# x fetched once, and four transposes of the probabilities in place of two

### What does this kernel compute?

```python
Wh = h @ W
Whc = Wh.reshape(B, C, k, Fd)                      # k = 64
e = leaky(jnp.squeeze(Whc @ a, -1), ALPHA)
blocks = adj.reshape(B, C, k, C, k)[:, idx, :, idx, :]
blocks = jnp.transpose(blocks, (1, 0, 2, 3))
scores = jax.nn.softmax(blocks * e[..., :, None], axis=-1)
out = jnp.einsum('bcij,bcjf->bcif', scores, Whc)
y = leaky(out @ W1 + b1, MLP_ALPHA)
y = leaky(y @ W2 + b2, MLP_ALPHA)
y = y @ W3 + b3
z = layernorm(y + out) * ln_g + ln_b
result = layernorm(x + z)
```

### What was edited?

x is fetched once, in natural order, into a ring of sixteen buffers, eight groups ahead; the factors, the product and the residual read the same buffer. adj comes in the order that goes with it: partition half t of tile s holds block 2s + t. The probabilities are therefore transposed tile by tile, four transposes with 128 x 64 in and 64 x 128 out in place of two of 128 x 128, and both copies to pT read partitions 0 to 63.

```diff
@@ -63,10 +63,7 @@
         b3_rest, b3_rest2 = sb("b3_rest", [P, F]), sb("b3_rest2", [P, F])
         b3_rows = sb("b3_rows", [P, F], bf16)
 
-
-
-        xt = [sb(f"x{i}", [P, TG, F]) for i in range(RING)]
-        xe = [sb(f"xe{i}", [P, TG, F]) for i in range(RING)]
+        xt = [sb(f"x{i}", [P, TG, F]) for i in range(2 * RING)]
         at = [sb(f"adj{i}", [P, TG, BLK]) for i in range(RING)]
         e_junk = sb("e_junk", [P, TG, F])
         e_low = [sb(f"e_low{i}", [P, TG]) for i in range(2)]
@@ -113,8 +110,7 @@
         step, bias_step = sem("step"), sem("bias_step")
         W3_summed, b3_summed, W3_mean_made, b3_mean_made = (
             sem(n) for n in ("W3_summed", "b3_summed", "W3_mean_made", "b3_mean_made"))
-        x_loaded = [sem(f"x_loaded{i}") for i in range(RING)]
-        xe_loaded = [sem(f"xe_loaded{i}") for i in range(RING)]
+        x_loaded = [sem(f"x_loaded{i}") for i in range(2 * RING)]
         adj_loaded = [sem(f"adj_loaded{i}") for i in range(RING)]
         stored = [sem(f"stored{i}") for i in range(RING)]
         e_summed, e_lowered, e_made = sem("e_summed"), sem("e_lowered"), sem("e_made")
@@ -136,14 +132,10 @@
         def rows_of(flat, g):
             return bass.AP(tensor=flat.tensor, offset=g * (ROWS * F), ap=[[F, P], [P * F, TG], [1, F]])
 
-        def half_rows_of(g, t):
-            return bass.AP(tensor=x_flat.tensor, offset=(g * ROWS + t * (ROWS // 2)) * F,
-                           ap=[[F, BLK], [BLK * F, TG], [1, F]])
-
         def blocks_of(g, t):
             step = BLK * (N + 1)
-            return bass.AP(tensor=adj.tensor, offset=(g // GPB) * (N * N) + ((g % GPB) * BG + TG * t) * step,
-                           ap=[[N, BLK], [step, TG], [1, BLK]])
+            return bass.AP(tensor=adj.tensor, offset=(g // GPB) * (N * N) + ((g % GPB) * BG + t) * step,
+                           ap=[[N, BLK], [2 * step, TG], [1, BLK]])
 
         def wide(v):
             return v[:, :].rearrange("p (s o) -> p s o", o=1).broadcast_to([P, TG, BLK])
@@ -157,13 +149,6 @@
 
         @block.sync
         def _(sync):
-            def load_xe(g):
-                if real(g):
-                    wait(sync, e_summed, g - RING)
-                    for t in range(2):
-                        sync.dma_start(xe[g % RING][BLK * t:BLK * t + BLK, :, :],
-                                       half_rows_of(g, t)).then_inc(xe_loaded[g % RING], 16)
-
             def load_adj(g):
                 if real(g):
                     wait(sync, scaled, g - RING)
@@ -173,9 +158,9 @@
 
             def load_x(g):
                 if real(g):
-                    wait(sync, sx_done, g - RING)
-                    wait(sync, u_made, g - RING)
-                    sync.dma_start(xt[g % RING][:, :, :], rows_of(x_flat, g)).then_inc(x_loaded[g % RING], 16)
+                    wait(sync, sx_done, g - 2 * RING)
+                    wait(sync, u_made, g - 2 * RING)
+                    sync.dma_start(xt[g % len(xt)][:, :, :], rows_of(x_flat, g)).then_inc(x_loaded[g % len(xt)], 16)
 
             def store(g):
                 if real(g):
@@ -186,9 +171,8 @@
             sync.dma_start(W_sb[:, :], W[:, :]).then_inc(wa_loaded, 16)
             for n in range(-RING, LAST + 1):
                 store(n - 5)
-                load_xe(n + 8)
+                load_x(n + 8)
                 load_adj(n + 8)
-                load_x(n + 6)
             for k in range(RING):
                 sync.wait_ge(stored[k], 16 * (GROUPS // RING))
 
@@ -227,7 +211,7 @@
             def residual(g):
                 if real(g):
                     wait_dma(pool, x_loaded, g)
-                    pool.tensor_tensor(u[g % 4][:, :, :], xt[g % RING][:, :, :], each_tile(b_bc),
+                    pool.tensor_tensor(u[g % 4][:, :, :], xt[g % len(xt)][:, :, :], each_tile(b_bc),
                                        ALU.add).then_inc(u_made, 1)
 
             def normalised(g):
@@ -297,9 +281,9 @@
 
             def e_sums(g, tiles):
                 if real(g):
-                    wait_dma(dve, xe_loaded, g, 2)
+                    wait_dma(dve, x_loaded, g)
                     for s in tiles:
-                        last = V.tensor_tensor_reduce(out=e_junk[:, s, :], in0=xe[g % RING][:, s, :], in1=wa_ps,
+                        last = V.tensor_tensor_reduce(out=e_junk[:, s, :], in0=xt[g % len(xt)][:, s, :], in1=wa_ps,
                                                       scale=1.0, scalar=0.0, op0=ALU.mult, op1=ALU.add,
                                                       accum_out=e_ps[g % 2][:, s:s + 1])
                     if TG - 1 in tiles:
@@ -467,8 +451,8 @@
                     for k in range(2):
                         half = slice(BLK * k, BLK * k + BLK)
                         last = S.activation(
-                            pT[g % 2][half, :, k, :].rearrange("p (t h) i -> p t h i", h=2),
-                            pt_ps[half, 0:2 * P].rearrange("p (h t i) -> p t h i", h=2, t=2), ACT.Copy)
+                            pT[g % 2][half, :, k, :],
+                            pt_ps[0:BLK, :].rearrange("p (s t i) -> p s t i", s=TG, t=2)[:, :, k, :], ACT.Copy)
                     last.then_inc(pT_made, 1)
 
             def sx_copy(g):
@@ -561,10 +545,8 @@
             def turn(g):
                 if real(g):
                     wait(pe, prob_made, g)
-                    for h in range(2):
-                        last = T.transpose(pt_ps[:, h * P:(h + 1) * P],
-                                           prob[g % 2][:, 2 * h:2 * h + 2, :].rearrange("p t j -> p (t j)"),
-                                           ident[:, :])
+                    for s in range(TG):
+                        last = T.transpose(pt_ps[0:BLK, s * P:(s + 1) * P], prob[g % 2][:, s, :], ident[:, :])
                     last.then_inc(transposed, 1)
 
             def attend(g):
@@ -572,7 +554,7 @@
                     wait_dma(pe, x_loaded, g)
                     wait(pe, pT_made, g)
                     for s in range(TG):
-                        last = T.matmul(sx_ps[:, s * P:(s + 1) * P], xt[g % RING][:, s, :],
+                        last = T.matmul(sx_ps[:, s * P:(s + 1) * P], xt[g % len(xt)][:, s, :],
                                         pT[g % 2][:, s, :, :].rearrange("p t i -> p (t i)"), start=True, stop=True)
                     last.then_inc(sx_done, 1)
 
```

### What does the profiler show before the change?

One profiled execution on the slowest core, in us unless ns is written; L12 is line 12 of the kernel. 1 busy time (PEld: TensorE's weight loads), 2 busy tenths in 40 slices (PEclk: granted clock), 3 DMA queues, 4 the chain that ended last, 5 costly groups with the idle time before them and its releaser, 6 DMA issues.

```text
span 197.2 us, 4454 instructions
## 1 busy us (share of the span) xinstructions
PE 171.1 (87%) x1013; PEld 123.7 (63%) x1013; DVE 174.2 (88%) x1032; ACT 162.6 (82%) x587; POOL 142.9 (72%) x243
## 2 busy tenths in 40 slices
PE   2758999999999999999999999999999999999400
PEld 1325777667776667766776667766667667777200
DVE  1754589999999999999999999999999999987871
ACT  0624888999999999999999999999999999999621
POOL 4268646788888888888888888888888888876222
PEclk9999999999999999999999999999999999999955
DMA  4697766777798766666666665666631121121113
GB/s 122 149 239 207 200 190 173 222 179 216 199 257 230 199 178 173 171 177 174 170 167 173 186 183 157 178 173 188 174 105 55 53 60 46 31 81 58 55 53 106
DMA packets 70074, 30.11 MB, mean 153 GB/s; under 512 B 20000, under 2 KB 70048, under 8 KB 70048
## 3 DMA queue, kind: packets, MB, share of 16 engines
q1 hardware_dynamic: 68752, 29.44, 54.0%
q10 hardware_dynamic: 1296, 0.40, 1.0%
HBM read 21.43 MB, written 8.39 MB: 151 GB/s over the span
## 4 chain that ended last, share of the span: by engine, by line
DVE 62%; issue 12%; POOL 10%; ACT 8%; SPq 2%; DMA 2%; PE 2%; DVEq 1%; ACTq 0%; POOLq 0%
DVE z_ps L383 13%; DVE stats L399 11%; DVE e_junk L302 10%; DVE r L393 8%; DVE own_ps L406 5%; POOL o L238 4%; DVE own_ps L302 4%; ACT y L516 3%; ACT lnv L508 3%; DMA adj<-in_adj 2%; DVE own_ps L356 2%; DVE var L344 2%; DVE own_ps L363 2%; POOL u L230 1%; SPq L164 1%
## 5 line engine op out<-in xcount | busy, mean ns | idle before, releaser
L238 POOL TENSOR_SCALAR o<-r,rstd,nmr 128x128 f32<-128x128 f32 x96 | 41.9, 451 | 9.7 <-DVE nmr L376 9.7
L575 PEld LDWEIGHTS sx_ps<-pT,x 128*128 128x128 f32 x256 | 31.6, 191 | 18.1 <-issue 18.0
L600 PE MATMUL z_ps<-W3c,y 128*128 128x128 f32 x256 | 37.0, 288 | 6.1 <-ACT y L488 6.0
L230 POOL TENSOR_TENSOR u<-x,b_bc 128x512 f32<-128x512 f32 x32 | 40.9, 1277 | 0.0
L594 PEld LDWEIGHTS z_ps<-Wc,sx 128*128 128x128 f32 x256 | 33.6, 192 | 11.1 <-issue 10.3
L600 PEld LDWEIGHTS z_ps<-W3c,y 128*128 128x128 f32 x256 | 31.0, 191 | 12.7 <-ACT y L488 12.4
L383 DVE SCALAR_TENSOR_TENSOR z_ps<-z_ps,rstd,g_bc 128x128 f32<-128x128 f32 x128 | 36.3, 352 | 1.2
L211 POOL TENSOR_TENSOR prob<-prob,probinv 128x256 f32<-128x256 f32 x32 | 19.6, 613 | 24.0 <-DVE probinv L333 24.0
L302 DVE CUSTOM_DVE_ANT_0 e_junk<-xe,own_ps 128x128 f32<-128x128 f32 x128 | 33.5, 302 | 1.9 <-DMA xe<-in_x 1.9
L496 ACT ACTIVATE sq_junk<-z_ps 128x128 f32<-128x128 f32 x128 | 33.7, 278 | 1.6 <-PE z_ps L600 1.4
L575 PE MATMUL sx_ps<-pT,x 128*128 128x128 f32 x256 | 33.8, 275 | 0.9 <-ACT pT L469 0.9
(11 more groups left out here) (66 smaller groups left out, 251.0 us busy)
## 6 DMA issues: line engine op xcount, KB each, us to landing
xe<-in_x SPq DMA_DIRECT2D x64, 128.0 KB, 3.1
x<-in_x SPq DMA_DIRECT2D x32, 256.0 KB, 3.4
out<-o SPq DMA_DIRECT2D x32, 256.0 KB, 2.3
adj<-in_adj SPq DMA_DIRECT2D x64, 64.0 KB, 2.7
W_sb<-in_L_gnn_W ACTq DMA_DIRECT2D x3, 64.0 KB, 2.8
W_sb<-in_L_gnn_W SPq DMA_DIRECT2D x1, 64.0 KB, 2.4
b_bc<-in_L_gnn_b ACTq DMA_DIRECT2D x1, 64.0 KB, 3.7
b_bc<-in_L_gnn_ln_b ACTq DMA_DIRECT2D x1, 64.0 KB, 4.1
```

The lines of the kernel that those rows point to most:

```text
L230: pool.tensor_tensor(u[g % 4][:, :, :], xt[g % RING][:, :, :], each_tile(b_bc), ALU.add).then_inc(u_made, 1)
L238: last = pool.tensor_scalar(o[g % RING][:, s, :], r[g % 4][:, s, :], rstd[(g + 1) % 4][:, 1, s:s + 1], nmr[g % 4][:, s:s + 1], op0=ALU.mul ...
L575: last = T.matmul(sx_ps[:, s * P:(s + 1) * P], xt[g % RING][:, s, :], pT[g % 2][:, s, :, :].rearrange("p t i -> p (t i)"), start=True, sto ...
L600: last = T.matmul(z_ps[g % 3][:, s, :], y2[g % 2][:, s * P:(s + 1) * P], W3c[:, :], start=False, stop=s == TG - 1)
```

### How long did it take before?

| what | before |
|---|---|
| median of three runs | 199.11 us (198.85 to 199.28) |
| the profiled execution's own time | 199.04 us |
| its span | 197.2 us |
| VectorE (DVE) busy | 174.2 us, 88% |
| TensorE (PE) busy | 171.1 us, 87% |
| ScalarE (ACT) busy | 162.6 us, 82% |
| GpSimd (POOL) busy | 142.9 us, 72% |
| granted TensorE clock, mean | 0.975 |
| HBM read, written | 21.43 MB, 8.39 MB |
| chain of waits, share of VectorE | 62% |
| transfers xe<-in_x | 64 of 128 KB, 3.1 us to landing |
| transfers x<-in_x | 32 of 256 KB, 3.4 us to landing |
| transfers adj<-in_adj | 64 of 64 KB, 2.7 us to landing |

### What was predicted before the run?

The prediction took VectorE to bound the steady part, with TensorE and ScalarE close behind. Its terms, -1.0 + 0.3 + 0.3, gave -0.4 us, taken to -0.6 us for earlier loads and lighter DMA traffic: 198.5 us, range 197.5 to 199.8 us.

### Did it help?

Run time stayed within half a per cent, up by 0.43%.

| what | before | after |
|---|---|---|
| median | 199.06 us (12 runs) | 199.81 us (12 runs) |
| ratio | 1 | 1.0043, 95% interval 1.0025 to 1.0061 |
| profiled execution's own time | 199.04 us | 199.64 us |
| its span | 197.2 us | 197.8 us |

The change makes the kernel slower by 0.43%, 0.75 us between the medians. On another chip the changed kernel took 200.44 us against 199.79 us, ratio 1.0027 (1.0007 to 1.0046). The ratios are estimates of their own and differ a little from the quotient of the two medians (here 1.0038).

What follows compares the result with a forecast made beforehand.

Steps and rivals of the forecast that it cites:

- What bounds the middle: Steady part: VectorE, busy 19.86 us in 20, sets 5.3 us a group; idle time on TensorE and ScalarE absorbs 0.22 us more.
- The 0.3 us that it allowed for a tie: Steady part: the delay reaching ScalarE's first activation is taken up there, a tie put at 0.01 us a group.
- Its way to slower: Steady part: 0.22 us overruns both slacks by 0.05 us or more a group, +1.5 against -0.8 us: 199.8 us; slower 0.20.
- What the transposes cost outside the middle: Ramp and end: the longer transposes on TensorE give back 0.2 us in the ramp and about 0.1 us at the end.
- The gain at the start: Start: with x in one issue a group, the second group's adj is issued 1.3 us sooner, counted as 1.0 us gained.
- The further 0.2 us: Somewhat earlier loads of x and lighter DMA traffic, taking the total from -0.4 us to -0.6 us.

### Why was the prediction wrong?

The prediction was 198.5 us, 0.6 us less than the kernel before; the changed kernel took 199.81 us, 0.75 us more.

**What bounds the middle: right.** It said that VectorE sets 5.3 us a group, that four transposes in place of two add 0.22 us to TensorE, and that 0.21 us of idle time on TensorE and 0.24 us on ScalarE take that up. Measured: 0.21 us added, and 25 passes of VectorE in the middle in 132.19 us after the change and 132.39 to 132.40 us in the four other profiles with four transposes, against 132.38 to 132.45 us in the three with two. The 0.3 us that it allowed for a tie is nil. Its way to slower was that the slack in the middle would be overrun, and it gave 199.8 us; that the kernel took 199.81 us is a coincidence, as the middle didn't lengthen.

**What the transposes cost outside the middle: right in kind, too small.** It allowed 0.2 us in the ramp and 0.1 us at the end. They cost 0.21 to 0.23 us from GpSimd's first work on the second group's scores to VectorE's first rstd (the scale factor of the norm), 0.13 us from there to the second rstd, and 0.16 to 0.20 us in the last six passes: 0.5 us, in every kernel that has them. With x fetched once and the four transposes put back to two, the ramp's second interval and the last passes took 5.38 and 28.85 us again, as before. In those stretches TensorE, not VectorE, sets the pace: in the ramp the chain of waits stays on TensorE from 18.0 to 29.2 us, through three rounds of transposes, where before the chain left it at 22.4 us; near the end VectorE is busy for 4.02 us of 5, ScalarE waits 0.16 and 0.20 us for TensorE, and TensorE's rounds are 5.20 us apart where they were 5.09 and 5.10 us.

**The gain at the start: this is the step that failed.** It said that x in one issue a group brings the second group's adj 1.3 us sooner, of which 1.0 us would reach the scores, the bytes ahead of it being the same. The issues did come 1.5 us sooner (3.69 against 5.22 us), but the scores began at 10.95 us, and at 11.21 us in a second profile, against 10.64 us. So the term of -1.0 us was nothing or a loss. The landing followed how fast the DMA engines worked off what was queued, and not the issue. From 3 to 9 us they moved 208, 133 and 147 GB/s before the change and 235, 177 and 117 GB/s after it, in steps of 2 us: 8% more bytes in all, for issues 1.5 us sooner, and a slump at the end, while three loads that each read one row of 512 B 128 times were under way on ScalarE's queue. With all later loads of x and adj held back until 7.24 us, the adj issued by 4.95 us still let the scores start only at 11.05 us. With two of the row loads in the changed kernel moved to a later time the engines moved 184 GB/s from 7 to 9 us, SyncE's queue 0.35 MB in place of 0.13 MB, the scores started at 10.23 us, and the kernel took 199.02 us against 199.73 us for the kernel before on that chip. In the kernel before the same move gave 198.87 us against 199.79 us, with scores at 10.57 us; so without the rows in the way the scores of the changed kernel began 0.34 us sooner, in one profile of each, and with the rows in the way no sooner. "The bytes ahead of it are the same, so I count 1.0 us" was the wrong inference: the same bytes ahead, worked off at a rate that the issue doesn't set, mean the same landing. The further 0.2 us that it took off for earlier loads of x and lighter DMA traffic had no row behind it and didn't come: in the middle the DMA engines' share fell from 0.63 to 0.45, and the passes kept their length in all profiles but the first.

The Trainium skill, in "DMA: Bandwidth & Descriptors", section "Queues, rings and completion order", says that each DMA engine takes packets in turn from every queue that has work for it. The runs agree with this as far as they show it: from 7 to 9 us of the changed kernel both queues moved data (0.11 MB on ScalarE's, 0.13 MB on SyncE's), and SyncE's moved 0.35 MB when two of ScalarE's loads were issued later.

**The cause of the outcome.** The main cause is the 0.5 us that the two added transposes of each group cost in the ramp and at the end, where TensorE is the chain, with the gain at the start that should have paid for it missing. The spans of the profiles of the kernel before and of the changed one differ by 0.6 us: +0.31 us to the scores of the second group, +0.34 us in the ramp, -0.24 us in the middle and +0.16 us in the last passes; the -0.24 us was in no other pair of profiles. With the transposes alone changed and x still fetched twice the kernel took 200.21 us against 199.73 us, ratio 1.0018 (1.0000 to 1.0036).

**What stays open.** Whether fetching once costs something at the start, beside bringing no gain. By the medians and the lengths of the later stages the scores of the second group begin 0.5 us later than before on one chip and 0.2 us later on another; among executions with a mean granted clock of 0.973 or more the changed kernel took 1.0 us more than the kernel before on the latter (200.44 against 199.44 us), of which the transposes explain 0.5 us. But single profiles scatter: the scores began at 11.57 us in the kernel with the transposes alone changed, whose loads are those of before in size and place in the order, and at 10.64 us in the one profile of the kernel before. That kernel also reads the blocks of adj and the first copy of x in the new order; that this order costs time isn't excluded by the profiles, though by the medians its scores began no later (11.3 against 11.4 us). The kernel with x fetched once and two transposes measured 1.0032 (1.0007 to 1.0057), so some loss is likely, and part of it was TensorE's clock: at a mean of 0.973 or more it was 0.27 us over the kernel before (199.76 against 199.49 us). Nor was it tried why the row loads go slowly: that each reads one row many times is one reading, that they share the engines with another queue is another. The second alone, by bytes, is too little: 0.09 MB fewer on ScalarE's queue went with 0.22 MB more on SyncE's. The runs don't tell more.

### What carries over to other kernels?

Before you count on an earlier issue, look at the rate at which the DMA engines move data between issue and landing. If they are busy, or crawl at half the rate they show a few microseconds later, the landing won't follow the issue, and a load of small use now (here the bias rows of the norm, issued at 4.3 us and first used at 18.5 us) may be what to move. And price an addition to an engine with a little slack by stage: 0.21 us a group was free in the 25 passes where another engine set the pace, and cost 0.5 us in the few at either end where that engine was the chain.

### What did the runs show of the hardware?

- Moving the issue of two loads of one row each (64 KB written, 512 B read 128 times) from 4.7 and 5.3 us to 10.2 and 10.6 us took 0.9 us off the kernel before, 198.87 against 199.79 us, ratio 0.9945 (0.9920 to 0.9970): as much as the change under study moved, or more. Among executions at a mean granted clock of 0.973 or more it was 0.6 us.
- From 7 to 9 us that move took 0.10 MB off ScalarE's queue (0.12 to 0.02 MB) and put 0.22 MB onto SyncE's (0.17 to 0.39 MB).
- An execution's time goes with its mean granted clock though no other thing is changed: of 35 executions of the kernel before on one chip, 20 had a mean below 0.973 and took 199.93 us in the median, 15 had more and took 199.49 us.
- The start repeats badly: the changed kernel's second scores began at 10.95 and 11.21 us in two profiles, and anywhere from 10.64 to 11.66 us over five kernels with the rows early, while the length of each later stage agreed within some hundredths of a microsecond between kernels of one kind in all but two places (15.72 us in one ramp, by the clock, and 132.19 us for the 25 passes of the first profile after the change, where the others had 132.38 to 132.45 us).
- With the fetch alone changed, TensorE's granted clock fell to 0.50 in the ramp of the profiled execution, from 16 to 19 us, after TensorE had been busy for 0.53, 0.44, 0.43 and 0.67 of successive microseconds. The Trainium skill, in "TensorE: Matmul & The Clock Gate", section "Part 1: The HAM clock gate (the 'warmup' mystery)", says that the halved clock is the default state and that activity releases it; the 0.50 and 1.00 of these rows are those two levels, 1.2 and 2.4 GHz, and the 1.00 came back at 19 us, with TensorE busy for the whole of each microsecond from 16 us on.
